# First block by halves, wider copies of heads, half activations in PSUM, residual products moved

**Profile.** One profiled execution on the slowest core, in us unless ns is written; L12 is line 12 of the kernel. 1 busy time (PEld: TensorE's weight loads), 2 busy tenths in 40 slices (PEclk: granted clock), 3 DMA queues, 4 the chain that ended last, 5 costly groups with the idle time before them and its releaser, 6 DMA issues.

```text
span 115.4 us, 2074 instructions; the slowest of 8 cores (114.0 to 115.4 us)
## 1 busy us (share of the span) xinstructions
PE 101.2 (88%) x731; PEld 83.6 (72%) x731; DVE 83.9 (73%) x231; ACT 59.6 (52%) x133; POOL 33.5 (29%) x72
## 2 busy tenths in 40 slices
PE   6997998698999899789989978999379799899990
PEld 4675778577867568779979957998269598678860
DVE  5734566797768978799999999169897852475761
ACT  5042007948816333579997888264376365213800
POOL 7700578000000000049997774034005400000000
PEclk9999999999999999999999999999999999999999
DMA  3698999800000000000000000000000000000001
GB/s 74 133 263 256 329 312 329 322 35 0 0 6 0 0 0 0 0 3 0 9 0 0 0 0 0 0 6 0 3 0 0 0 6 0 0 0 6 0 0 45
DMA packets 1420, 6.16 MB, mean 53 GB/s; under 512 B 305, under 2 KB 770, under 8 KB 1154
## 3 DMA queue, kind: packets, MB, share of 16 engines
q1 hardware_dynamic: 1266, 5.90, 16.8%
q10 hardware_dynamic: 144, 0.13, 0.4%
HBM read 5.90 MB, written 0.13 MB: 52 GB/s over the span
## 4 chain that ended last, share of the span: by engine, by line
PE 50%; DVE 34%; ACT 7%; issue 6%; POOL 1%; DVEq 0%; ACTq 0%
PE bank L629 8%; DVE z_s L1087 6%; PE bank L359 4%; PE bank L460 3%; DVE negmax L969 3%; PE bank L487 3%; PE bank L694 3%; DVE Kp L964 3%; PE bank L622 2%; PE bank L736 2%; DVE stats L997 2%; DVE Qs L961 1%; PE bank L452 1%; ACT ET L808 1%; PE bank L376 1%
## 5 line engine op out<-in xcount | busy, mean ns | idle before, releaser
L335 POOL TENSOR_TENSOR h_s<-ET 128x256 f32<-128x256 f32 x25 | 17.6, 739 | 33.4 <-ACT ET L862 32.9
L359 PE MATMUL bank<-drive_in 128*128 128x256 bf16 x171 | 24.1, 283 | 1.1 <-DVE drive_in L902 1.1
L862 ACT ACTIVATE ET<-z_s,l2w 128x512 f32<-128x512 f32 x32 | 20.3, 710 | 3.5 <-DVE z_s L1087 3.5
L359 PEld LDWEIGHTS bank<-drive_in 128*128 128x128 bf16 x171 | 17.0, 102 | 3.9 <-DVE drive_in L902 1.1
L629 PE MATMUL bank<-h_s,W 128*128 128x256 f32 x64 | 17.6, 385 | 1.8 <-DVE h_s L1075 1.4
L1087 DVE TENSOR_TENSOR z_s<-bank,PB 128x1024 f32<-128x1024 f32 (+1 forms) x17 | 18.6, 1150 | 0.0
L629 PEld LDWEIGHTS bank<-h_s,W 128*128 128x128 f32 x64 | 10.5, 188 | 3.6 <-DVE h_s L1075 2.5
L622 PE MATMUL bank<-XN_C,W_hi 128*128 128x256 f32 x32 | 12.6, 395 | 0.0
L969 DVE TENSOR_REDUCE negmax<-bank 128x2 f32<-128x512 f32 (+1 forms) x16 | 8.5, 584 | 1.9 <-PE bank L429 1.2
L624 PE MATMUL bank<-XN_lo,W_hi 128*128 128x256 f32 x32 | 8.9, 283 | 0.0
L622 PE MATMUL bank<-XN_C,W_lo 128*128 128x256 f32 x32 | 8.9, 279 | 0.0
(11 more groups left out here) (261 smaller groups left out, 205.9 us busy)
## 6 DMA issues: line engine op xcount, KB each, us to landing
W<-in_W SPq DMA_DIRECT2D x2, 2048.0 KB, 16.0
exw<-in_exw SPq DMA_DIRECT2D x1, 836.0 KB, 19.1
l3w<-in_l3w SPq DMA_DIRECT2D x1, 304.0 KB, 4.6
l1w<-in_l1w SPq DMA_DIRECT2D x1, 256.5 KB, 5.6
xs<-in_x ACTq DMA_DIRECT2D x1, 128.0 KB, 2.3
out<-XN_T SPq DMA_DIRECT2D x1, 128.0 KB, 1.7
wd<-in_wd SPq DMA_DIRECT2D x1, 64.5 KB, 2.1
Sdown<-in_Sdown SPq DMA_DIRECT2D x1, 32.0 KB, 19.9
```

Of the source, the lines that this page charges most:

```text
L335: nc.gpsimd.tensor_tensor(h_s[:, f % H_RING, :], g_s[:, f % G_RING, 0, :], g_s[:, f % G_RING, 1, :], ALU.add).then_inc(s_hp, 1)
L359: nc.tensor.matmul(bank[b][:, 0:N], drive_in[:, 0:P], drive_in[:, :], start=True, stop=True)
L862: nc.scalar.activation(g_s[:, f % G_RING, :, :], z_s[:, f // 2 % Z_RING, f % 2, :, :], ACT.Gelu, bias=b1[:, f:f + 1]).then_inc(s_g, 1)
```

**Old kernel.**

| | before |
|---|---|
| time, median of 3 runs | 117.1 us (116.53 to 117.36) |
| the profiled execution's own time | 117.15 us |
| its span, slowest core | 115.4 us |
| spans of the eight cores | 114.0 to 115.4 us |
| busy PE / PEld / DVE / ACT / POOL | 101.2 / 83.6 / 83.9 / 59.6 / 33.5 us |
| chain that ended last, by engine | PE 50%, DVE 34%, ACT 7%, issue 6%, POOL 1% |
| granted TensorE clock | 9 (90% or more) in all 40 slices |
| bytes read from HBM | 5.90 MB |

**Task.**

```python
# block 0: b, c have 16 rows each
b = einsum("mc,bcn->bnm", Wb, x); c = einsum("mc,bcn->bmn", Wc, x); d = einsum("oc,bcn->bno", Wd, x)
x = gamma * (softmax(b @ c) @ d) + x
# block 1: 8 heads of 16 over 256 positions, weights W_qkv, bias, W_proj
x = x + attention(group_norm(x))
# block 2, on tokens
t = t + softmax(ln(t) @ ln(t).T) @ ln(t)
t = t + sum over the 2 best gates p of sum over 8 experts e of gelu(p * ln(t) @ W1[e] + b1) @ W2[e] + b2_sum
# block 3: RMS norm and rotation of q and k, 8 heads, window of 32 keys
t = t + window_attention(ln(t)) @ W_o
t = t + mixture(ln(t))
```

**Change tried.**

- First block: `wbc` is now one [128, 128] weight, so one product gives b (rows 0 to 15) and c (rows 32 to 47); ScalarE and VectorE copy them into zeroed tiles, and the scores follow, then the values. The exponentials are turned by a plain transpose; 1/sum is turned apart and multiplied in at the end, gamma at the copy of the values. Output, residual and statistics go by halves of the tokens.
- Heads: the four groups are q and k of each t; VectorE copies the q tiles with 512 columns each and one of the k pieces, ScalarE three k pieces of [64, 512].
- Feed-forward: in six of the seven slices whose sum VectorE does, the gelu is two activations of 256 columns, the first into PSUM bank 6.
- The four residual products behind the feed-forward move to f = 23, and the banks of the third block's sums change with them; the two residual products of its input stand together ahead of its projection.
- Third block: two small VectorE steps of its norm move behind the first reduction, the cosine product reads PSUM, and GpSimd's split of the expert weights waits for the third block's maxima.
- Filler counts and some zeroings move.

```diff
-QK_BANKS, V_BANK, V3_BANK = (1, 2), 6, 7
-XC_BANKS, R2_BANKS = (0, 3), (5, 4)
+QK_BANKS, V_BANK, V3_BANK = {1: (1, 2), 3: (3, 4)}, 6, 7
+XC_BANKS, R2_BANKS = (5, 2), (0, 1)
...
-    "l0_start": 9, "l0_wbc": 3, "l0_max": 6, "l0_turn": 2, "l0_stats": 7, "l0_norm": 12,
+    "l0_start": 10, "l0_bc": 2, "l0_max": 2, "l0_turn": 2, "l0_stats": 3, "l0_norm": 12,
...
-        wbc = sb("wbc", [16, 2, P])
+        wbc = sb("wbc", [P, P])
...
-        gstats, gmv, gm, gv = sb("gstats", [P, 6]), sb("gmv", [P, 2]), sb("gm", [P, 2]), sb("gv", [P, 2])
+        rinv_row = XN_C0
+        gstats, gmv, gm, gv = sb("gstats", [P, NT, 6]), sb("gmv", [P, 2]), sb("gm", [P, 2]), sb("gv", [P, 2])
...
+        HALF_IN_PSUM = DVE_SUMS[:-1]
...
 
                 pool.wait_ge(s_l1w, 16)
-                pool.wait_ge(s_r0, 1)
+                pool.wait_ge(s_r0, NT)
+                pool.wait_ge(s_xn0, 1)
                 nc.gpsimd.tensor_scalar(RB_C[:, :], R_C[:, :], bp, None, ALU.add).then_inc(s_rb, 1)
...
@@ -362,44 +366,59 @@
                 pe.wait_ge(s_drive, 1)
                 drive("l0_start", 7)
                 pe.wait_ge(s_wb, 16)
-                nc.tensor.matmul(bank[0][:, 0:P], wbc[:, 0, :], wbc[:, 1, :], start=True, stop=True).then_inc(s_wbc, 1)
-                drive("l0_wbc", 7)
                 pe.wait_ge(s_x, 16)
-                pe.wait_ge(s_wbcs, 1)
-                nc.tensor.matmul(bank[1][:, 0:N], Wbc[:, :], xs[:, :], start=True, stop=True).then_inc(s_q, 1)
+                nc.tensor.matmul(bank[0][:, 0:N], wbc[:, :], xs[:, :], start=True, stop=True).then_inc(s_bc, 1)
+
+                def values_of_l0(t):
+                    nc.tensor.matmul(bank[2 - t][:, T(t)], xs[:, T(t)], WdT, start=True, stop=True).then_inc(s_d, 1)
+
+                def turn_l0(t):
+                    pe.wait_ge(s_E0, t + 1)
+                    for kt in range(NT):
+                        ins = nc.tensor.transpose(bank[5 + t][:, T(kt)], E0[:, t, T(kt)], ident[:, :])
+                    ins.then_inc(s_ET0, 1)
+
+                def turn_rinv_l0(t):
+                    pe.wait_ge(s_ri0, t + 1)
+                    nc.tensor.transpose(bank[3 + t][:, T(t)], rinv0[:, t:t + 1].broadcast_to([P, P]), ident[:, :]).then_inc(s_ET0, 1)
+
+                def outputs_l0(t):
+                    for kt in range(NT):
+                        ins = nc.tensor.matmul(bank[(7, 2)[t]][:, T(t)], d_s[:, kt, :], ET0[:, kt, T(t)], start=(kt == 0), stop=(kt == NT - 1))
+                    ins.then_inc(s_O0, 1)
+
+                drive("l0_bc", 7)
+                pe.wait_ge(s_bs, 1)
+                pe.wait_ge(s_cs, 1)
+                for t in range(NT):
+                    nc.tensor.matmul(bank[3 + t][:, 0:N], bc_s[:, 0, T(t)], bc_s[:, 1, :], start=True, stop=True).then_inc(s_S0, 1)
                 pe.wait_ge(s_wd, 16)
                 for t in range(NT):
-                    ins = nc.tensor.matmul(bank[2][:, T(t)], xs[:, T(t)], WdT, start=True, stop=True)
-                ins.then_inc(s_d, 1)
-                pe.wait_ge(s_qs, 1)
-                for t in range(NT):
-                    nc.tensor.matmul(bank[3 + t][:, 0:N], q_s[:, T(t)], xs[:, :], start=True, stop=True).then_inc(s_S0, 1)
+                    values_of_l0(t)
                 drive("l0_max", 7)
-
-                for t in range(NT):
-                    pe.wait_ge(s_dg, t + 1)
-                    for kt in range(NT):
-                        ins = nc.tensor.matmul(bank[5 + t][:, T(kt)], E0[:, t, T(kt)], diag0[:, t, :], start=True, stop=True)
-                    ins.then_inc(s_ET0, 1)
+                pe.wait_ge(s_ident, 1)
+                turn_l0(0)
+                turn_rinv_l0(0)
+                turn_l0(1)
                 drive("l0_turn", 7)
-                pe.wait_ge(s_ds, 1)
+                pe.wait_ge(s_ds, NT)
                 pe.wait_ge(s_ET0v, 1)
+                outputs_l0(0)
+                turn_rinv_l0(1)
                 pe.wait_ge(s_ET0a, 1)
-                for kt in range(NT):
-                    ins = nc.tensor.matmul(bank[7][:, 0:N], d_s[:, kt, :], ET0[:, kt, :], start=(kt == 0), stop=(kt == NT - 1))
-                ins.then_inc(s_O0, 1)
+                outputs_l0(1)
 
                 pe.wait_ge(s_groups, 3)
                 pe.wait_ge(s_bqkv, 16)
-                nc.tensor.matmul(bank[QK_BANKS[0]][:, 0:2 * P], ones[0:1, :], bqkv[:, 0:2 * P], start=True, stop=False)
+                nc.tensor.matmul(bank[QK_BANKS[1][0]][:, 0:2 * P], ones[0:1, :], bqkv[:, 0:2 * P], start=True, stop=False)
                 nc.tensor.matmul(bank[0][:, 0:2], ones[0:1, :], eps_row[:, :], start=True, stop=False)
-                drive("l0_stats", 3)
+                drive("l0_stats", 5)
                 pe.wait_ge(s_mm, 1)
                 nc.tensor.matmul(bank[0][:, 0:2], groups4[:, :], gmv[:, :], start=False, stop=True).then_inc(s_gm, 1)
-                nc.tensor.matmul(bank[QK_BANKS[1]][:, 0:2 * P], ones[0:1, :], bqkv[:, 0:2 * P], start=True, stop=False)
+                nc.tensor.matmul(bank[QK_BANKS[1][1]][:, 0:2 * P], ones[0:1, :], bqkv[:, 0:2 * P], start=True, stop=False)
                 for t in range(NT):
                     nc.tensor.matmul(bank[V_BANK][:, T(t)], ones[0:1, :], bqkv[:, 2 * P:3 * P], start=(t == 0), stop=False)
-                drive("l0_norm", 3)
+                drive("l0_norm", 5)
 
                 def project(L, xn_c, W):
 
...
@@ -407,9 +426,7 @@
                     for t in range(NT):
                         if L == 3:
                             pe.wait_ge((s_xn[2], s_xc[2])[t], 1)
-                        nc.tensor.matmul(bank[QK_BANKS[t]][:, 0:2 * P], xn_c[:, T(t)], W[:, 0:2 * P], start=(L == 3), stop=True).then_inc(s_qk[L], 1)
-                        if L == 3 and t == 0:
-                            residual_rows(1)
+                        nc.tensor.matmul(bank[QK_BANKS[L][t]][:, 0:2 * P], xn_c[:, T(t)], W[:, 0:2 * P], start=(L == 3), stop=True).then_inc(s_qk[L], 1)
                     for t in range(NT):
                         ins = nc.tensor.matmul(bank[V][:, T(t)], xn_c[:, T(t)], W[:, 2 * P:3 * P], start=(L == 3 and t == 0), stop=(t == NT - 1))
...
@@ -495,23 +512,18 @@
                             ins = nc.tensor.transpose(to[:, T(t)], o_raw[:, half, T(t)], ident[:, :])
                         ins.then_inc(s_oB[L], 1)
 
-                    free = 7 if L == 1 else 0
+                    free = 7 if L == 1 else 2
                     drive(f"l{L}_prep", free)
-                    if L == 3:
-                        pe.wait_ge(s_R[2], 1)
-
-                    for t in range(NT):
-                        if L == 1 and t == 1:
-                            pe.wait_ge(s_v[L], 1)
-                        for g in range(2):
-                            for kind in range(2):
-                                pe.wait_ge(s_hi[L], 2 * t + kind + 1)
-                                pe.wait_ge(s_lo[L], 2 * t + kind + 1)
-                                for b in range(2):
-                                    first = HPB * (2 * g + b)
-                                    ins = nc.tensor.transpose(bank[3 + 2 * t + g][:, T(2 * kind + b)],
-                                                              qk_T[:, t, kind, first:first + HPB, :, :].rearrange("p h r d -> p (h r d)"),
-                                                              ident[:, :])
+                    for t in range(NT):
+                        for kind in range(2):
+                            if L == 1 and t == 1 and kind == 1:
+                                pe.wait_ge(s_v[L], 1)
+                            pe.wait_ge(s_hi[L], 2 * t + kind + 1)
+                            pe.wait_ge(s_lo[L], 2 * t + kind + 1)
+                            for b in range(BLOCKS):
+                                ins = nc.tensor.transpose(bank[3 + 2 * t + kind][:, T(b)],
+                                                          qk_T[:, t, kind, HPB * b:HPB * (b + 1), :, :].rearrange("p h r d -> p (h r d)"),
+                                                          ident[:, :])
                             ins.then_inc(s_qkT[L], 1)
                     drive(f"l{L}_after_qkt", free)
                     if L == 3:
@@ -519,11 +531,13 @@
                     pe.wait_ge(s_lo[L], 2 * NT)
                     pe.wait_ge(s_picks, len(picks) + 1)
                     if L == 1:
-                        pe.wait_ge(s_kzero, 2)
-                    pe.wait_ge(s_QKv[L], 3 * NT)
+                        pe.wait_ge(s_kzero, 3)
+                    if L == 3:
+                        pe.wait_ge(s_R[2], 1)
+                    pe.wait_ge(s_QKv[L], 3)
+                    pe.wait_ge(s_QKa[L], 3)
                     for u in range(0, 3):
                         scores(u)
-                    pe.wait_ge(s_QKa[L], 3 * NT)
                     for u in range(0, 3):
                         scoresT(u)
                     scores(3)
...
                 for f in range(FT):
+                    if f == RESIDUAL_AT:
```

(137 more changed lines are left out.)

3 lines of the change are left out of this document (1 added, 2 removed).

**Effect.** Run time went down by 2.6%.

| | before | after |
|---|---|---|
| time, median | 117.10 us (116.53 to 117.36) | 113.92 us (113.65 to 114.57) |
| ratio to before | 1 | 0.9744, 95% interval 0.9707 to 0.9781 |
| the profiled execution's own time | 117.15 us | 114.57 us |
| its span, slowest core | 115.4 us | 112.8 us |
| spans of the eight cores | 114.0 to 115.4 us | 110.3 to 112.8 us |

A fourth execution of the old kernel fell in the chip's slow state, took 124.48 us and is left out. The kernel is 3.2 us faster by the medians, and the cores have moved apart: the same program now takes 110.3 us on one core and 112.8 us on another. These lines of the view by core of the kernel after give span and mean granted clock.

What follows compares the result with a forecast made beforehand. The span was taken as a chain of small steps between TensorE, VectorE and ScalarE. Savings of 1.4 + 0.8 + 1.1 + 1.1 = 4.4 us gave 112.7 us, range 111.4 to 115.0.

Steps and rivals of the forecast that it cites:

- First block: Start through first attention: weights' product and diagonal leave the chain, output by halves hides value products; net about 1.4 us gained.
- The strongest way to slower: First block up to first attention: thinner fillers drop the clock to 1.2 GHz, 5.7 us of products double; 118.4 us, slower 0.06.
- Zeroing in the way: First block: a 0.91 us zeroing of the keys stands where the group product is awaited; some 0.45 us lost.
- Copies of heads: Two attentions: fewer, wider copies of heads save 0.4 us in each, 0.8 us together.
- Feed-forward: Feed-forward: VectorE sums get shorter, but ScalarE's activations limit the gain; about 1.1 us survives.
- the shorter sum: Feed-forward: a VectorE sum with one term in PSUM takes about 0.45 us instead of 0.80.
- the new limit: Feed-forward: ScalarE's four activations take 2.57 us with 0.42 us idle ahead; each split activation costs some 0.1 us more.
- Third block: Feed-forward's end to third block's norm: moved residual products and small VectorE steps start the second sum of squares 1.1 us earlier.

**Why the prediction was right and where it was wrong.**

The kernel was forecast at 112.7 us and took 113.92: faster, within the range, by about three quarters of the gain (3.2 of 4.4 us). The gain comes from the feed-forward and the third block; the first block, which was to bring the most, brings nothing to the slowest core.

**First block, forecast 1.4 us net: this step failed.** At full speed it is there: on one core of the changed kernel the projection starts at 14.72 us, where the old kernel's cores started it at 15.83 to 16.56. But the step took TensorE's speed as the same on all cores and all along. On some cores the products up to 8.9 us run at half speed (score products 2.05 us instead of 1.10), on others the granted clock falls to 1.2 GHz between 12 and 20 us (twelve fillers 2.74 us instead of 1.48, the projection 1.91 instead of 1.13). The first score of the first attention then starts anywhere from 20.01 to 22.28 us; before it was 21.00 to 21.72. The time is that of the slowest of eight cores. With the old first block alone put back into the changed kernel the time was 113.63 us, no slower than the whole change, with all core spans at 110.8 to 111.9 us and none of 32 with a mean granted clock under 0.99; with the new one 13 of 32 were under it. The slow start itself isn't new: in the old kernel the four score products took 1.03 to 1.75 us. But there they started at 6.0 to 6.3 us, and in the new one at 5.1 to 5.4, where they took 1.10 to 2.05.

**The strongest way to slower, thinner fillers that let the clock fall: half right.** The clock fell in the place named, at a cost of 2.2 us on the core that set the time (first score at 22.16 against 20.01 us on the fastest), not 5.7. The cause was misjudged: with the old filler counts back the kernel took 114.25 us and still had 12 of 32 core spans under 0.99, though none under 0.975; with more fillers at the start and ahead of the group product it took 114.03 us, with 14 of 32, one of them under 0.975. So the thin fillers go with the longer falls only (the lower mean clocks): with them 13 of 64 core spans (the changed kernel, and the same without GpSimd's wait) were under 0.975. What else in the new first block brings the fall, and why the speed rises early on one core and late on another, stays open; the trace shows equal busy time (1.30 and 1.29 us of 2) ahead of a core that fell and one that did not. The two losses often meet on one core: in the four traces with the new first block, the 12 cores whose score products took at most 1.2 us all kept a mean clock of 0.998 or more, and 13 of the other 20 fell under 0.99. A late rise alone doesn't do it, as none of the 32 cores traced with the old first block fell, though 16 of them took over 1.2 us.

**Zeroing in the way, forecast 0.45 us lost: right.** The read of the group product came 0.93 us after that product started (11.58 to 12.51 us), 0.43 us before (13.50 to 13.93).

**Copies of heads, forecast 0.8 us in the two attentions: near the size by luck, in the wrong place.** With the narrow copies put back (on top of the old first block) the time rose by 0.68 us, but only 0.06 and 0.14 us of it lay in the two attentions; wider copies are fewer but longer, and the scores now wait for the last one of both engines. Some 0.5 us came from two pauses on ScalarE and VectorE further on, which the old kernel also has (0.28 us in the feed-forward, where TensorE's down products start later, and 0.23 us in the head of the third block). That the number of instructions ahead shifts them is an argument, not shown.

**Feed-forward, forecast 1.1 us: the shorter sum right, the new limit wrong, the size larger.** A sum on VectorE fell from 0.80 to 0.41 us. ScalarE was to set the new pace, with 0.1 us more for each split activation. A split one takes 0.81 us from start to start and a whole one 0.62, so 0.2 us more; but it is TensorE that ends the stage: near the end it waited 0.99 us for VectorE's sums before, and now it runs without a wait from its first down product on. The stage fell from 25.39 to 23.93 us on an old core that sets the time, and from 24.71 us on four others. The 0.67 us between these go with one VectorE sum, of 1.68 us instead of 0.98 beside GpSimd's sums. With whole activations put back (on top of the old first block) the time rose by 0.87 us, and the stage to 24.71 us on every core. So 0.87 us is shown for the halves; the long sum didn't come back, and which part of the change keeps it away was not tried.

**Third block, forecast 1.1 us: right.** The second sum of squares starts 1.0 us earlier, counted from the first output copy of the feed-forward. Which of the moved steps brings how much of it was not taken apart.

**Missed altogether: GpSimd's wait.** The change holds GpSimd's split of the expert weights back until the maxima are done. The sum had no term for it. Without that one wait a subtraction of 6 columns took 1.19 us instead of 0.17, and the stage 0.39 us more. The stage from the third block's first score to the end fell by 0.80 us in all at the full clock; the other half was not taken apart.

The main cause of the measured 3.2 us is thus the later part, which alone, with the old first block, made the kernel 3.4 us faster (117.05 to 113.63 us). Between the core that set the time before and the one that sets it now (2.6 us apart, as the profiled execution was the slowest of its four), 1.46 us of the gain lie in the feed-forward, 0.97 in the head of the third block and 0.53 behind its scores, while the first block's 1.8 us were spent by TensorE's half speed on the cores that set the time.

**What to carry to other kernels.**

A gain in the first microseconds of a program on eight cores is only worth what the slowest core keeps of it: compare spans and first starts of all cores over several executions, not one core's chain. A VectorE step that has two operands in SBUF while GpSimd reads SBUF is worth moving: put one operand in PSUM (0.41 instead of 0.80 us here), or move GpSimd's work behind it (0.17 instead of 1.19 us). When a stage is shortened, look at which instruction stands in the new shadow (here a 0.91 us zeroing and twelve fillers in front of the projection).

**What the runs showed of the hardware that was not expected.**

- The granted clock of the records doesn't show the slow start: score products of 2.05 and of 1.10 us both stand in stretches with 1.00.
- The clock can fall on one core and not on another with the same work: 0.50 from 14 to 18 us on core 5, 1.00 on core 3. In the 2 us ahead of core 5's fall TensorE was busy for 1.30 us. Its longest stop there was 0.70 us, and core 3 had one of 0.71 us. The Trainium skill (TensorE: Matmul & The Clock Gate, "HAM oscillation — how this bites in real kernels") has an example in which the clock falls behind waits of TensorE for transfers that are longer than its work; the stops here are far shorter.
- Pauses of 0.2 to 0.3 us come and go on ScalarE and VectorE when copies far ahead of them are replaced by fewer, wider ones (the first gelu starts 1.10 or 0.79 us behind the first gate product).
- A VectorE sum with both operands in SBUF took 0.79 to 1.68 us beside GpSimd's sums and 0.42 us when these were over; with one operand in PSUM it took 0.41 us beside them.
